# Pair terms copied straight to their rows, four picked chunks instead of five, new orders on the engines, and larger stores of A in a three-layer CIN

**Profile.** One profiled execution on the slowest core, in us unless ns is written; L12 is line 12 of the kernel. 1 busy time (PEld: TensorE's weight loads), 2 busy tenths in 40 slices (PEclk: granted clock), 3 DMA queues, 4 the chain that ended last, 5 costly groups with the idle time before them and its releaser, 6 DMA issues.

```text
span 76.2 us, 1135 instructions
## 1 busy us (share of the span) xinstructions
PE 71.8 (94%) x368; PEld 51.3 (67%) x368; DVE 48.1 (63%) x48; ACT 34.5 (45%) x51; POOL 41.4 (54%) x45
## 2 busy tenths in 40 slices
PE   3999599999999999999999999999999999999970
PEld 1325178677266277888888888888878888877740
DVE  1047999985839579999985994997970300303541
ACT  0933898917986699728449247008400021000000
POOL 4979968977459449993004598920067330053200
PEclk9999999999999999999999999999999999999999
DMA  0899999999999954243599980000000000000000
GB/s 14 257 337 284 402 361 348 350 385 384 390 417 397 341 170 128 83 119 101 117 402 381 298 345 22 9 0 4 0 0 0 0 0 0 9 0 0 0 0 0
DMA packets 7673, 13.06 MB, mean 171 GB/s; under 512 B 851, under 2 KB 3987, under 8 KB 7283
## 3 DMA queue, kind: packets, MB, share of 16 engines
q1 hardware_dynamic: 7059, 12.21, 46.2%
q10 hardware_dynamic: 608, 0.77, 3.2%
HBM read 11.93 MB, written 1.05 MB: 170 GB/s over the span
## 4 chain that ended last, share of the span: by engine, by line
PE 84%; DMA 7%; POOL 3%; DVE 1%; issue 1%; SPq 1%; POOLq 0%; DVEq 0%
PE a_ps L612 29%; PE x_ps L612 29%; DMA w_sb<-w 7%; PE z_ps L606 6%; PE a_ps L711 5%; PE a_ps L684 3%; PE a_ps L673 2%; PE x_ps L646 2%; PE a_ps L672 2%; POOL w_sb L314 2%; POOL z_lo L318 2%; PE a_ps L698 1%; PE x_ps L795 1%; PE a_ps L699 1%; DVE x L584 1%
## 5 line engine op out<-in xcount | busy, mean ns | idle before, releaser
L612 PE MATMUL x_ps<-feat,w_hi 128*128 128x512 f32 x64 | 18.8, 393 | 0.0
L612 PE MATMUL a_ps<-feat,a_hi 128*128 128x512 f32 x64 | 16.3, 396 | 0.0
L282 POOL TENSOR_TENSOR x<-x 128x512 f32<-128x512 f32 x6 | 7.8, 1294 | 14.6 <-DVE x L527 14.4
L364 ACT ACTIVATE feat<-z_ps 128x1024 fp32r<-128x1024 f32 x11 | 11.2, 1025 | 10.0 <-DVE z_ps L484 8.5
L268 POOL TENSOR_TENSOR xs<-x_in,xs 32x512 fp32r<-32x512 f32 x7 | 9.0, 1291 | 11.3 <-ACT xs L364 11.2
L612 PEld LDWEIGHTS x_ps<-feat,w_hi 128*128 128x128 f32 x64 | 12.0, 188 | 2.7
L612 PEld LDWEIGHTS a_ps<-feat,a_hi 128*128 128x128 f32 x64 | 11.8, 188 | 2.8 <-DVE x L527 0.2
L275 POOL TENSOR_TENSOR feat<-products_of,feat 128x1024 fp32r<-128x1024 f32 x5 | 13.0, 2591 | 1.0 <-DVE w_hi L515 0.7
L527 DVE SCALAR_TENSOR_TENSOR x<-a_ps,vec,x 128x512 f32<-128x512 f32 x7 | 5.2, 749 | 12.2 <-PE a_ps L673 12.2
L484 DVE TENSOR_TENSOR z_ps<-x_in,r_in 128x1024 f32<-128x1024 f32 x6 | 10.3, 1742 | 1.0 <-DMA r_in<-xr 0.7
L491 DVE TENSOR_TENSOR feat<-z_ps,feat 128x1024 fp32r<-128x1024 f32 x8 | 9.8, 1222 | 1.0 <-ACT feat L364 0.8
(11 more groups left out here) (76 smaller groups left out, 73.0 us busy)
## 6 DMA issues: line engine op xcount, KB each, us to landing
w_sb<-w SPq DMA_DIRECT2D x9, 512.0 KB, 8.9
r_in<-xr SPq DMA_DIRECT2D x3, 1024.0 KB, 9.9
x_in<-xl SPq DMA_DIRECT2D x8, 256.0 KB, 6.8
a_by_fields<-at_sb SPq DMA_DIRECT2D x8, 96.0 KB, 2.6
x<-x ACTq DMA_DIRECT2D x1, 512.0 KB, 4.6
x<-x SPq DMA_DIRECT2D x1, 512.0 KB, 6.5
w_sb<-w SPq DMA_DIRECT2D x1, 256.0 KB, 6.1
a_by_fields<-at_sb SPq DMA_DIRECT2D x4, 64.0 KB, 2.8
```

The lines of the kernel that those rows point to most:

```text
L282: nc.gpsimd.tensor_tensor(x1[:, 0, :], x1[:, 0, :], x1[:, c, :], ALU.add).then_inc(acc_done, 1)
L364: return nc.scalar.activation(dst, src, ACT.Copy)
L612: nc.tensor.matmul(bank, weights[:, k, :], feat[:, c, part, k, :], start=(start and k == 0), stop=False)
```

**Old kernel.**

| | before |
|---|---|
| median of 3 runs (lowest to highest) | 78.02 us (77.93 to 78.11) |
| the profiled execution's own time | 78.02 us |
| its span | 76.2 us |
| TensorE matmul busy | 71.8 us (94%) in 368 |
| VectorE, ScalarE, GpSimd busy | 48.1, 34.5, 41.4 us |
| chain that ended last | TensorE 84%, DMA 7%, GpSimd 3% |
| HBM read, written | 11.93, 1.05 MB |

**Computes.**

```python
X0 = inputs.reshape(-1, 32, 64); Xi = X0
for W, b in ((W1, b1), (W2, b2), (W3, b3)):
    Wr = W.reshape(128, 32, Xi.shape[1])
    Xi = einsum('bhd,bmd,ohm->bod', X0, Xi, Wr) + b[None, :, None]
    pools.append(Xi.sum(axis=-1))
return concatenate(pools, axis=-1) @ fc_W.T + fc_b
```

**Patch.**

- The tail's source is a new input `x_pairs`, permuted on the host so that the 32 rows of a chunk's pairs lie together. ScalarE copies them to two row groups of `zz` and VectorE subtracts the third (`pairs_hi`, `pairs_lo`). `spread16`, `save_zz`, `z16_lo` and the 0/1 matrix `spread` go.
- `x_pairs` is loaded on SyncE's queue behind chunk 2, where ScalarE's queue had loaded its predecessor first.
- `PICKED` is 4: chunk 4's right fields are loaded, and all its low parts are made by VectorE.
- ScalarE rounds W1's main part ahead of chunk 0's features.
- A's rounds stand together on TensorE, and a store takes two rounds (6 stores for 12).
- The orders of all the engines and of the loads are new.

```diff
-PICKED = 5
+PICKED = 4
-        ZEROS, A_OUT, F_MAIN, F_REST = 4, 16 * 12, 16 * 2 * J, 16 * 5
+        ZEROS, A_OUT, F_MAIN, F_REST = 4, 16 * 6, 16 * 2 * J, 16 * 5
@@ SyncE
-                sp.dma_start(bass.AP(scratch.tensor, (left + FIELDS * t) * M, [[EXT * M, rows], [1, FIELDS * M]]),
-                             at_sb[64 * g:64 * g + rows, t, :]).then_inc(a_out, 16)
+                sp.dma_start(bass.AP(scratch.tensor, (left + FIELDS * t) * M, [[EXT * M, rows], [1, 2 * FIELDS * M]]),
+                             at_sb[64 * g:64 * g + rows, t:t + 2, :].rearrange("p t n -> p (t n)")).then_inc(a_out, 16)
             load_x(1)
+            load_x(2)
+            sp.dma_start(x16[:, :, :], x_pairs).then_inc(x16_in, 16)
             sp.dma_start(w1_sb[:, :, EVEN:, :], w1[:, :, EVEN:, :]).then_inc(w1_rest_in, 16)
...
             load_w2(3)
+            load_right(PICKED)
+            load_x(4)
             load_x(5)
-            load_right(PICKED)
-            load_x(6)
-            for t in range(ROUNDS):
-                sp.wait_ge(a_saved, t + 1)
+            load_right(PICKED + 1)
+            sp.dma_start(fcb_sb[:, :], fc_b).then_inc(fcb_in, 16)
+            for t in range(0, ROUNDS, 2):
+                sp.wait_ge(a_saved, t + 2)
@@ ScalarE
+            def pairs_hi(t, again):
+                first = TERM_HI2 if again else TERM_HI
+                copy(zz[first:first + H, t, :], x16[H * t:H * t + H, 0, :]).then_inc(zz_hi, 1)
...
             split_x(0)
+            act.wait_ge(w_sum, 1)
+            copy(w1_hi[:, 0:TILES, :], w1_sb[:, 0, 0:TILES, :]).then_inc(w_hi_done, 1)
+            hi(0, 0)
+            split_x(1)
+            hi(0, 1)
+            split_x(2)
             act.wait_ge(z16_done, 1)
             copy(z16_hi[:, :], x16[:, 0, :]).then_inc(hi16_done, 1)
-            split_x(1)
-            hi(0, 0)
-            act.wait_ge(w_sum, 1)
-            copy(w1_hi[:, 0:TILES, :], w1_sb[:, 0, 0:TILES, :]).then_inc(w_hi_done, 1)
-            hi(0, 1)
-            split_x(2)
-            save_zz(0)
...
-            save_x1(0)
-            hi(2, 1)
-            split_x(4)
-            save_a(0)
-            save_a(1)
-            hi(3, 0)
-            save_x1(1)
+            hi(2, 0)
+            hi(2, 1)
+            save_a(0)
+            hi(3, 0)
+            save_a(1)
+            save_x1(0)
             save_a(2)
+            pairs_hi(2, 0)
             save_a(3)
-            split_x(5)
+            pairs_hi(2, 1)
+            pairs_hi(3, 0)
+            save_x1(1)
             hi(3, 1)
             hi(4, 0)
-            save_zz(1)
             hi(4, 1)
+            pairs_hi(3, 1)
             save_x1(2)
@@ VectorE
+            def pairs_lo(t):
+                dve.wait_ge(hi16_done, 1)
+                rows = slice(H * t, H * t + H)
+                nc.vector.tensor_tensor(zz[TERM_LO:TERM_LO + H, t, :], x16[rows, 0, :], z16_hi[rows, :].bitcast(f32),
+                                        ALU.subtract).then_inc(zz_lo, 1)
...
+            pairs_lo(0)
+            mult(3, 0)
+            pairs_lo(1)
+            lo(2)
+            lo(3)
+            pairs_lo(2)
+            mult(3, 1)
+            mult(4, 0)
+            mult(4, 1)
+            lo(4)
+            second_lo(4)
+            mult(5, 0)
+            pairs_lo(3)
+            mult(5, 1)
+            lo(5)
             dve.wait_ge(f_main_in, F_MAIN)
             nc.vector.tensor_tensor(f1[:, 0:TILES, :], f1[:, 0:TILES, :], f2[:, 0:TILES, :], ALU.add).then_inc(f_sum, 1)
+            second_lo(5)
@@ TensorE
-            keep_clock(6)
-            spread16(0)
-            x1_main(0, 0)
+            keep_clock(5)
+            x1_hi(0, 0)
+            x1_main(0, 1)
...
             x1_tail(0)
+            pick_right(3, 0)
             a_round(0)
+            x1_low_weights(1, 1)
             a_round(1)
+            a_round(2)
+            a_round(3)
...
+            x1_lo(3, 0)
+            x1_main(3, 1)
+            x1_main(4, 0)
...
+            x1_hi(5, 0)
+            x1_lo(5, 0)
+            x1_hi(5, 1)
             a_product(0)
+            x1_lo(5, 1)
+            x1_tail(5)
             a_product(1)
             a_product(2)
+            a_product(3)
             x1_product(6)
```

More of the change, by code:

```diff
@@ L35, with cin_kernel @@
 V_COLS = 64
-def cin_kernel(nc, x, xl, xr, w1, w2, w3, vecs, fc_b, out):
+def cin_kernel(nc, x, xl, xr, x_pairs, w1, w2, w3, vecs, fc_b, out):
     f32 = mybir.dt.float32
@@ L71, in cin_kernel @@
         ident = early_sb("ident", [P, P])
-        spread = early_sb("spread", [P, PAIRED, P], f32r)
         vt_sb = early_sb("vt_sb", [P, M])
-        early_sb("rest_of_chunk_6", [P, per_chunk - (3 * W_PARTS + A_PARTS + 2 + PAIRED) * M])
+        early_sb("rest_of_chunk_6", [P, per_chunk - (3 * W_PARTS + A_PARTS + 2) * M])
         x16 = early_sb("x16", [P, 2, N])
         z16_hi = early_sb("z16_hi", [P, N], f32r)
-        z16_lo = early_sb("z16_lo", [P, N], f32r)
         at_sb = early_sb("at_sb", [P, ROUNDS, N])
@@ L125, in cin_kernel @@
         w2_in = [sem(f"w2_in{i}") for i in range(ROUNDS)]
-        zz_ready, zz_saved, w1_rest_in, out_done = sem("zz_ready"), sem("zz_saved"), sem("w1_rest_in"), sem("out_done")
+        zz_hi, zz_lo, w1_rest_in, out_done = sem("zz_hi"), sem("zz_lo"), sem("w1_rest_in"), sem("out_done")
         a_out, f_main_in, f_rest_in = sem("a_out"), sem("f_main_in"), sem("f_rest_in")
@@ L130, in cin_kernel @@
         lo_done = [sem("lo_done_a"), sem("lo_done_b")]
-        z16_done, hi16_done, lo16_done, xsum_done = sem("z16_done"), sem("hi16_done"), sem("lo16_done"), sem("xsum_done")
+        z16_done, hi16_done, xsum_done = sem("z16_done"), sem("hi16_done"), sem("xsum_done")
         pick32_done, pick_done = sem("pick32_done"), sem("pick_done")
         ident_done, ones_done, window_done = sem("ident_done"), sem("ones_done"), sem("window_done")
-        spread_done, blank_done = sem("spread_done"), sem("blank_done")
+        blank_done = sem("blank_done")
         zeros_done, fcb_in = sem("zeros_done"), sem("fcb_in")
@@ L164, in features_free @@
                 engine.wait_ge(v_ready, 1)
-                engine.wait_ge(zz_ready, 2)
             if c == 7:
@@ L168, in features_free @@
                 engine.wait_ge(a_out, A_OUT)
+                engine.wait_ge(zz_hi, 2 * PAIRED)
+                engine.wait_ge(zz_lo, PAIRED)
         def field_bank(c, half):
@@ L194, in load_right @@
             def load_right(c):
-                if c == PICKED:
-                    sp.wait_ge(spread_done, 3)
                 if c >= PICKED + 2:
@@ L218, in _ @@
             load_x(1)
+            load_x(2)
+            sp.dma_start(x16[:, :, :], x_pairs).then_inc(x16_in, 16)
             sp.dma_start(w1_sb[:, :, EVEN:, :], w1[:, :, EVEN:, :]).then_inc(w1_rest_in, 16)
-            load_x(2)
-            load_x(3)
             load_w3(0)
             load_w3(1)
+            load_x(3)
             load_w3(2)
@@ L227, in _ @@
             load_w2(1)
-            load_x(4)
             load_w2(2)
             load_w2(3)
+            load_right(PICKED)
+            load_x(4)
             load_x(5)
-            load_right(PICKED)
-            load_x(6)
-            for t in range(ROUNDS):
-                sp.wait_ge(a_saved, t + 1)
+            load_right(PICKED + 1)
+            sp.dma_start(fcb_sb[:, :], fc_b).then_inc(fcb_in, 16)
+            for t in range(0, ROUNDS, 2):
+                sp.wait_ge(a_saved, t + 2)
                 store_a(EXT, 0, t, 0)
@@ L238, in _ @@
                 store_a(H, 0, t, H)
+            load_x(6)
             sp.wait_ge(zeros_done, ZEROS)
@@ L249, in _ @@
                 scratch.tensor, FC2_COL * EXT * M, [[0, 3], [M, H], [1, M]])).then_inc(f_rest_in, 16)
-            load_right(PICKED + 1)
-            sp.wait_ge(lo16_done, 1)
+            load_right(PICKED + 2)
+            sp.wait_ge(zz_lo, PAIRED)
+            sp.wait_ge(zz_hi, 2 * PAIRED)
             sp.dma_start(x16[:, :, :].rearrange("p g n -> p (g n)"),
@@ L254, in _ @@
             load_x(7)
-            load_right(PICKED + 2)
-            sp.dma_start(fcb_sb[:, :], fc_b).then_inc(fcb_in, 16)
+            load_right(PICKED + 3)
             sp.wait_ge(y_done, 1)
@@ L289, in _ @@
                                         channel_multiplier=1).then_inc(pick32_done, 1)
-            nc.gpsimd.memset(r_in[:, 0, 0, :], 0.0).then_inc(spread_done, 1)
             nc.gpsimd.memset(window[:, :], 0.0).then_inc(zeros_done, 1)
@@ L299, in _ @@
                                     base=0, pattern=[[-1, P]], channel_multiplier=1).then_inc(ident_done, 1)
[L300 to L307, removed]
             pool.wait_ge(vec_in, 16)
@@ L315, in _ @@
                                     ALU.add).then_inc(w_sum, 1)
-            pool.wait_ge(hi16_done, 1)
+            pool.wait_ge(xs_lo, 1)
             pool.wait_ge(w_sum, 1)
[L318 to L321, removed]
             split_x(1)
             pool.wait_ge(xs_lo, 2)
+            pool.wait_ge(z16_done, 1)
```

(141 more changed lines are left out.)

**Effect.** Run time stayed within half a per cent, down by 0.49%.

The changed kernel was run 20 times, as was the kernel before. By the ratio of the runs that are kept it is 0.5% faster: 0.9951 of before (95% interval 0.9932 to 0.9970), 77.64 us by that ratio against 78.02 us. Its runs spread from 76.94 to 79.51 us, those of before from 77.90 to 78.38. The profiled execution took 78.03 us, the same as before. A ratio leaves out runs over 1.5% above their kernel's own fastest, here eight of the changed kernel's 20, of which three had a lower granted clock (0.974 to 0.978) and five, of 78.11 to 79.51 us, the full one; with those five kept the ratio of the means is 0.9992 (0.996 to 1.003, by resampling the runs), so the gain of 0.5% depends on that cut and is not shown to be there at all.

The account below looks back on a forecast made before the run. TensorE was taken as the limit, without a gap from 9.64 to 72.7 us. 3.0 + 0.2 us removed, less 0.6 + 1.0 + 0.6 given back, made about 1.0 us net: 77.0 us, range 75.3 to 78.8.

Parts of the forecast that it names:

- The work removed: On TensorE, eight spread matmuls and chunk 4's four picks go, at 0.23 us each: about 3.0 us.
- The start: TensorE's first layer should begin near 9.4 us instead of the spread at 9.64, counted as 0.2 us gained.
- the sum of the waits: New TensorE waits of 0.6, 1.0 and 0.6 us, set against 3.0 + 0.2 removed, leave about 1.0 us net.
- 0.6 us before chunk 0's second half: After the first layer's start, TensorE has a gap of about 0.6 us ahead of chunk 0's second half.
- 1.0 at A's rounds: Rounds 2 and 3 of A wait for copies behind three feature roundings: 1 to 1.6 us idle, 1.0 counted.
- 0.6 at chunk 4: Chunk 4's first layer waits for chunk 2's sum read on ScalarE: 0 to 1.5 us, 0.6 counted.
- A must come earlier: A, summed at 38.36 us just ahead of its use at 40.13, must come earlier for the gain to last.
- The strongest way to slower: Both waits in full and A a microsecond late give back 4.5 us against 3.2: 79.3 us; chance of slower 0.29.

Follow-up runs that it names:

- run 20: Not a label but a count: the changed kernel was run 20 times, as was the kernel before; ratio 0.9951.

**Why the prediction missed the size.**

**Outright.** The change takes 12 full matmuls from TensorE, 2.9 us of work, all in the stage from the first useful matmul to the A products (the matmuls of the later layers), and TensorE then stands still there for about as long, because the two engines that make its features, ScalarE and VectorE, keep their pace. That stage took 29.67 us, and with four matmuls (0.93 us) put back ahead of chunk 4 it took 29.65 us, at a time ratio to before of 0.9953 (0.9913 to 0.9992) against the change's 0.9951 (0.9932 to 0.9970). That is the main cause of a gain of at most 0.5%. The four matmuls show it by experiment for 0.93 us; for the rest it is read off the waits in the timeline.

**The work removed: right.** Eight spread matmuls and four picks were put at 3.0 us. In the two timelines their slots are 0.97, 0.93 and 1.04 us, 2.94 in all. From the first of them at 9.64 us to the A products at 39.99 us the stage took 30.35 us; less 2.94, and less 0.69 for the three matmuls of chunk 5 that the new order puts behind the first A product, it should take 26.72. It took 29.67, so 2.95 us came back. The start brought nothing.

**The step that failed: the sum of the waits, and so 1.0 us net.** The prediction took TensorE to be the limit and gave back 0.6 us before chunk 0's second half, 1.0 at A's rounds and 0.6 at chunk 4, 2.2 us in all, less 0.2 for an earlier start. Measured in the profiled execution: 0.54, none within A's last three rounds, and 0.99. Not priced at all were the waits at chunk 1's first features (0.21), at W3's transpose (0.29), at chunk 0's tail, which waits for a pair part on VectorE (0.44), and ahead of A's second round (0.20). All six make 2.67 us; the rest of the 2.95 lies in first matmuls behind a wait, which take longer. The first layer began at 9.66 us, not 9.4. The 0.75 us more given back, the 0.2 us not gained at the start and 0.06 less removed are the whole net gain of 1.0 us that was forecast, and the profiled execution is as long as that of before (78.03 and 78.02 us). That the ratio of 0.9951 lies on the side forecast is luck as much as anything: the mean of all the changed kernel's runs at the full granted clock is 0.06 us below that of before (ratio 0.9992, 0.996 to 1.003). The prediction named single waits on ScalarE, where both engines were near full: from 20 to 33 us ScalarE went from 10.44 to 12.27 us busy and VectorE from 9.81 to 10.90. Pair work (eight copies of 0.63 us, four subtractions of 0.68) was moved from the engine that had been the limit to the two that became it. So was chunk 4's second low part, 1.21 us of it from GpSimd to VectorE, and from 9.6 to 39.3 us GpSimd fell from 19.39 to 13.40 us busy while those two filled up.

**The condition that was named and priced at nothing: A must come earlier.** A, the matrix of the later layers, is stored, loaded again, summed and split. Its first part was summed 0.91 us earlier than before (37.45 us), its last part, ahead of which the low part is not made, 0.69 us later (40.04). Its loads on SyncE's queue were issued at 32.18 us, where before it was 30.31. The stores are issued early enough (the last at 27.5 us against 28.5), but took 4.2 us to land, where before it was 2.6: they stand on the queue behind another 1 MB, the right-hand fields of chunk 4. With 1 MB of such fields left out they took 2.5 us and the loads went out at 30.27. With 12 small stores they took 4.4, so their size is not it. In the Trainium skill, "DMA: Bandwidth & Descriptors", section "Queues, rings and completion order", each DMA engine takes the descriptors of a ring in order; by that a store starts only behind the loads ahead of it, and the traces agree (4.2 us against 2.5). A's low part is ready at 41.07 us and used at 41.14, so no earlier TensorE could have gained more than that in this execution, and with the four matmuls added, where the first layer began at 9.23 us, TensorE waited 0.56 us for it.

**One order for another gains nothing.** Reading chunk 2's sum one step earlier on ScalarE took away the gap of 0.99 us and cost one of 1.27 us at chunk 3's tail, ratio 1.0050 (1.0012 to 1.0087). Moving the pair part that this tail waits for cost 1.5 us at chunk 5, ratio 1.0054 (1.0022 to 1.0086). With less to load both waits stayed. By the runs at the full clock, too, both kernels are slower than the changed one (1.0050 and 1.0058 against 0.9992). Four copies given to GpSimd left the stage at 29.73 us. The Trainium skill, "GPSIMD Engine Reference", section "Specifications", has GpSimd's way to SBUF shared with VectorE, with contention for VectorE's instructions of two SBUF inputs; the traces agree: the pair subtraction took 0.98 us where GpSimd's copy had started ahead of it and 0.68 with GpSimd idle, and where the subtraction started first it took 0.68 and the copy 1.09 instead of 0.61.

**The strongest way to slower** (both waits in full and A a microsecond late, 79.3 us) did not come in the median. Its own terms, 0.6, 1.6, 1.5 and 1.0, make 4.7 us and not 4.5, so 79.5 us. Its last part is seen in variants: TensorE waited for A's low part 0.56 us with the four matmuls, 0.66 with 12 stores and 1.06 with chunk 2's sum read early.

**Left open.** Which of ScalarE and VectorE holds the stage was not told apart: no kernel took work from VectorE, and the one that took it from ScalarE gave VectorE slower neighbours. The first layer started between 8.64 and 9.69 us in ten kernels with the same front, depending on when W1 landed (its sum began between 5.6 and 6.7 us); with A's return that fits the wider spread of the runs, but why W1 lands so differently was not tried. Whether the change gains anything over all its runs is open as well.

**What to carry to other kernels.**

Before pricing work taken from a full engine, look at how full the engines are that feed it in that same stretch: here ScalarE was at 80% and VectorE at 75% before, and 94 and 84% after. With engines that full, in fixed orders that wait on each other, expect the freed time back as waits, and count every hand-over rather than the two that look worst. Do not pay for it with work on just those engines. A store that starts a long way back (store, load, sum, split) should be checked for what stands ahead of it on its queue: 1 MB of loads cost it 1.9 us.

**What the runs showed of the hardware.**

- A store's time to land rose from 2.5 to 4.2 us with 1 MB more queued ahead of it; halving the store's size did not lower it (4.4 us).
- A subtraction of 32 x 512 with both inputs in SBUF took 0.68 us on VectorE with GpSimd idle, and 0.98 and 1.06 us where a GpSimd instruction had started ahead of it. Where the subtraction started first it kept its 0.68 us, and GpSimd's copy of the same shape took 1.09 us instead of 0.61.
- A matmul of 128 x 512 that follows a wait takes about 0.3 us to the next one's start, where in the stream it is 0.23: two such matmuls took 0.54 us at 9.66, 11.13 and 14.84 us, at the full granted clock, and 0.46 in the stream.
